# Preparation reordered, the maximum per 256 columns, later loads of results and a split wait at the end

**Profile.** One profiled execution on the slowest core, in us unless ns is written; L12 is line 12 of the kernel. 1 busy time (PEld: TensorE's weight loads), 2 busy tenths in 40 slices (PEclk: granted clock), 3 DMA queues, 4 the chain that ended last, 5 costly groups with the idle time before them and its releaser, 6 DMA issues.

```text
span 311.6 us, 6682 instructions
## 1 busy us (share of the span) xinstructions
PE 232.3 (75%) x1632; PEld 202.8 (65%) x1633; DVE 245.1 (79%) x934; ACT 206.6 (66%) x513; POOL 177.8 (57%) x188
## 2 busy tenths in 40 slices
PE   0554675779184989999998999899998987987400
PEld 0443432345034889898998989888998886987300
DVE  4499978765873687899998999989999888597333
ACT  4726376387993688778878787778787785675300
POOL 8528877877787755544533746527465263273640
PEclk9999999575669899999999999999999999798755
DMA  5944744112576888788767988889888999973299
GB/s 144 259 137 128 213 139 123 48 53 110 167 242 225 293 284 330 244 306 298 281 239 276 300 322 288 246 298 285 298 298 220 317 324 329 338 218 103 57 241 244
DMA packets 63352, 72.15 MB, mean 232 GB/s; under 512 B 12330, under 2 KB 51277, under 8 KB 63328
## 3 DMA queue, kind: packets, MB, share of 16 engines
q1 hardware_dynamic: 53840, 61.23, 59.5%
q0 software_dynamic: 8768, 10.63, 13.3%
q10 hardware_dynamic: 720, 0.02, 0.1%
HBM read 18.96 MB, written 12.75 MB: 102 GB/s over the span
## 4 chain that ended last, share of the span: by engine, by line
PE 38%; DVE 25%; ACT 13%; issue 11%; DMA 6%; SPq 3%; DVEq 2%; POOL 0%; ACTq 0%; POOLq 0%
PE bank L1138 8%; PE bank L1140 7%; PE bank L1139 7%; PE bank L1079 6%; DMA xnT<-expert_rows 3%; PE bank L1051 3%; DVE zl L990 2%; ACT rows L673 2%; PE bank L1183 2%; SPq L400 2%; ACT zh L678 2%; DVE rows L941 2%; DVE xl L986 2%; DVE rows L998 2%; PE bank L1088 2%
## 5 line engine op out<-in xcount | busy, mean ns | idle before, releaser
L544 POOL DMA_INDIRECT expert_rows<-rows,idx x78 | 84.7, 1086 | 91.8 <-DVE rows L998 73.8
L531 POOL DMA_INDIRECT slot_rows<-rows,posu x64 | 71.3, 1114 | 25.1 <-issue 18.6
L1138 PE MATMUL bank<-xh,w 128*128 128x256 f32 x156 | 47.8, 306 | 15.7 <-DVE xl L986 11.7
L673 ACT ACTIVATE rows<-bank,bst 128x256 f32<-128x256 f32 x78 | 32.7, 470 | 26.6 <-PE bank L1140 24.4
L1138 PE MATMUL bank<-zh,wgs 128*128 128x256 f32 x156 | 48.9, 313 | 0.6 <-DVE zl L990 0.6
L1183 PE MATMUL bank<-w3t,sh 128*128 x156 | 42.2, 336 | 6.2 <-issue 4.0
L1139 PE MATMUL bank<-zh,wgs 128*128 128x256 f32 x156 | 45.4, 291 | 0.0
L1140 PE MATMUL bank<-zl,wgs 128*128 128x256 f32 x156 | 45.2, 290 | 0.0
L661 ACT ACTIVATE rows<-bank,bst 128x256 f32<-128x256 f32 x78 | 32.7, 472 | 18.8 <-PE bank L1140 18.7
L1140 PE MATMUL bank<-xl,w 128*128 128x256 f32 x156 | 44.2, 283 | 0.0
L1139 PE MATMUL bank<-xh,w 128*128 128x256 f32 x156 | 44.1, 283 | 0.0
(11 more groups left out here) (169 smaller groups left out, 577.1 us busy)
## 6 DMA issues: line engine op xcount, KB each, us to landing
w<-wt SPq DMA_DIRECT2D x39, 512.0 KB, 3.6
wgs<-wt SPq DMA_DIRECT2D x39, 512.0 KB
rows<-slot_rows SPq DMA_DIRECT2D x39, 132.0 KB
mult<-L_ffn_w SPq DMA_DIRECT2D x24, 128.0 KB, 3.3
rows<-L_attn_x SPq DMA_DIRECT2D x8, 256.0 KB, 5.8
mult<-L_ffn_wg SPq DMA_DIRECT2D x8, 256.0 KB, 3.6
mult<-L_attn_x POOLq DMA_DIRECT2D x8, 256.0 KB, 7.3
gx<-expert_rows SPq DMA_DIRECT2D x8, 256.0 KB, 4.6
```

The lines of the kernel that those rows point to most:

```text
L531: g.indirect_dma_start(out=slots_dram, in_=rows[:, c, :], in_offset=None, out_offset=bass.IndirectOffsetOnAxis(ap=posu[:, c, k:k + 1], axi ...
L544: g.indirect_dma_start(out=ys_dram, in_=y[:, at.slot(0, RING), h, :], in_offset=None, out_offset=bass.IndirectOffsetOnAxis(ap=idx[:, at.sl ...
L673: last = a.activation(act[:, f, :], p_s2[:, f * BLK:(f + 1) * BLK], ACT.Silu, bias=bst[:, at.slot(-1, RING), 2 * KF + f:2 * KF + f + 1])
L1138: t.matmul(dst, w_hi, hi, start=start, stop=False)
```

**Starting point.**

| what | value |
| --- | --- |
| time, median of 3 runs | 315.32 us (313.21 to 316.1) |
| profiled execution: time; span | 313.3 us; 311.6 us |
| busy share of PE, DVE, ACT, POOL | 75%, 79%, 66%, 57% |
| chain that ended last: PE, DVE, ACT, issue, DMA | 38%, 25%, 13%, 11%, 6% |

**Computes.**

```python
xn = _layernorm(x, axis=-1)
x = x + _L0_attn_ref(xn, ...) + _L0_ffn_ref(xn, ...)
# _L0_attn_ref: block-diagonal gates, then a cumulative form of the recurrence
gate_x = jax.nn.sigmoid(block_diag_linear(x, ig_w, ig_b))
gate_a = jax.nn.sigmoid(block_diag_linear(x, ag_w, ag_b))
log_a = -8.0 * gate_a * jax.nn.softplus(a_param)
a = jnp.exp(log_a)
multiplier = jnp.sqrt(jnp.clip(1.0 - jnp.exp(2.0 * log_a), 1e-07))
normed_x = x * gate_x * multiplier
p_prefix = jnp.clip(exclusive_cumprod(a), 1e-07)
h = p_prefix * jnp.cumsum(normed_x / p_prefix, axis=1)
# _L0_ffn_ref: for each expert e, weighted by its share we of the top 2
z = (x @ w1[e] + b1[e]) * (x @ w2[e] + b2[e])
out = out + we[..., None] * (_silu(z @ wg[e] + bg[e]) @ w3[e] + b3[e])
```

**Change tried.** The gate products on TensorE move one or two chunks earlier (PRODUCTS), and ScalarE's part of them a chunk after (GATES); splits and statistics move too. The square roots stand behind the copy of block 0. The maximum of the recurrence, 128 columns in each step, becomes one of 256 columns after steps 11 to 14 of a batch's eight, and for the first batch four of them after step 2; the scan takes its start from the previous scan's last column. The results of chunks 0 to 3 are loaded behind the last block's weights; those of 4 to 6 wait for the last block with a row of theirs, chunk 7 alone for the last block of all. Stores are issued by ScalarE behind its loop.

```diff
--- before.py
+++ after.py
...
-GATES = ((), (), (0, 1), (2, 3), (4,), (5,), (6, 7), ())
-SPLITS = ((0,), (1, 2), (3,), (4,), (5,), (6,), (7,), ())
+SPLITS = ((0,), (1, 2), (3,), (4, 5), (6,), (7,), (), ())
+LOWS = ((0,), (1, 2), (3,), (4,), (5,), (6,), (7,), ())
+GATES = ((), (0,), (1, 2), (3,), (4,), (5,), (6, 7), ())
+PRODUCTS = ((0,), (1,), (2, 3), (4,), (5,), (6,), (7,), ())
+STATS = ((3, 4), (5, 6, 7), (), (), (), (), (), ())
...
-        p_logit, p_bT = bank[2][:, 0:CT * E], bank[3][:, 0:3 * KF * E]
+        p_logit, p_bT = bank[2][:, 0:CT * E], bank[5][:, 0:3 * KF * E]
...
-                if at.static and 0 <= at.plus(0) - LOOPED < EARLY:
-                    if at.plus(0) == LOOPED:
-                        for i in range(RING):
-                            sp.wait_ge(s_scat[i], 16 * HALVES * ((SETTLED + RING - 1 - i) // RING))
-                    fetch(at.plus(0) - LOOPED)
+                if at.static and LOOPED <= at.plus(0) < LOOPED + 2 * RING:
+                    n, i = divmod(at.plus(0) - LOOPED, RING)
+                    if n == 0 and i == 0:
+                        sp.wait_ge(s_until, 1)
+                    done.append(sp.value_load(until[0:1, n, i:i + 1], min_val=16 * HALVES * 5, max_val=16 * HALVES * 10))
...
-            orr = out.rearrange("b (c p) h -> p (b c) h", p=P)
-            acc = mult[:].rearrange("p (c h) -> p c h", h=P)
-
-            def give(n):
-                sp.wait_ge(s_sum, n + 1)
-                sp.dma_start(orr[:, n * CT:(n + 1) * CT, :], acc[:, n * CT:(n + 1) * CT, :]).then_inc(s_out, 16)
-
-            sp.wait_ge(s_until, 1)
-            for n in range(2):
-                give(n)
             for i in range(RING):
-                sp.wait_ge(s_scat[i], sp.value_load(until[0:1, i:i + 1], min_val=16 * HALVES * 8, max_val=16 * HALVES * 10))
-                sp.sem_inc(s_done, 1)
-            for n in range(EARLY, CHUNKS):
+                sp.wait_ge(s_scat[i], 16 * HALVES * ((SETTLED + RING - 1 - i) // RING))
+            for n in range(EARLY):
                 fetch(n)
-            for n in range(2, CHUNKS):
-                give(n)
-            sp.wait_ge(s_out, 16 * CHUNKS)
+            for first, end, counts in ((EARLY, CHUNKS - 1, done[:RING]), (CHUNKS - 1, CHUNKS, done[RING:])):
+                for i in range(RING):
+                    sp.wait_ge(s_scat[i], counts[i])
+                    sp.sem_inc(s_done, 1)
+                for n in range(first, end):
+                    fetch(n)
...
-                for n in ((3, 4), (5, 6), (7,))[g] if g < 3 else ():
+                for n in STATS[g]:
                     deviation(n)
-                if g == 1:
+                if g == 0:
                     eng.wait_ge(s_bT, 1)
                     eng.wait_ge(s_bclear, 2)
                     a.activation(ball[:, :, 0:3 * KF], p_bT.rearrange("p (k e) -> p e k", e=E), ACT.Copy).then_inc(s_ball, 1)
-                if g == 2:
+                if g == 1:
                     eng.wait_ge(s_edge, 1)
                     eng.wait_ge(s_half, 1)
                 for q in GATES[g]:
...
-            for b in range(BATCH):
-                part = slice(b * TIME, (b + 1) * TIME)
-                eng.wait_ge(s_m1, b + 1)
-                a.activation(mult[:, part], mult[:, part], ACT.Sqrt, scale=-0.25).then_inc(s_mult, 1)
-            a.activation(spt[:, 0:1], one[:], ACT.Silu)
...
-            steps(eng, step, range(-1, FIRST), range(LOOPED, NBLK + 2))
+            step(At(-1, BODY - 1))
+            for b in range(BATCH):
+                part = slice(b * TIME, (b + 1) * TIME)
+                eng.wait_ge(s_m1, b + 1)
+                a.activation(mult[:, part], mult[:, part], ACT.Sqrt, scale=-0.25).then_inc(s_mult, 1)
+            a.activation(spt[:, 0:1], one[:], ACT.Silu)
+            steps(eng, step, range(0, FIRST), range(LOOPED, NBLK + 2))
+
+            orr = out.rearrange("b (c p) h -> p (b c) h", p=P)
+            acc = mult[:].rearrange("p (c h) -> p c h", h=P)
+            for n in range(CHUNKS):
+                eng.wait_ge(s_sum, n + 1)
+                a.dma_start(orr[:, n * CT:(n + 1) * CT, :], acc[:, n * CT:(n + 1) * CT, :]).then_inc(s_out, 16)
+            eng.wait_ge(s_out, 16 * CHUNKS)
...
-                own.mark(v.tensor_scalar(quarters[:], left[:], queued[0:1, len(UPDATES):len(UPDATES) + 1], None, ALU.add))
+                own.mark(v.tensor_scalar(lastr[:], count[0:1, CHUNKS - 1:, :], -1.0, None, ALU.add))
+                own.sync()
+                own.mark(v.tensor_scalar(lastr[:], lastr[:], BLK.bit_length() - 1, None, ALU.arith_shift_right))
+                own.sync()
+                own.mark(v.tensor_copy(lastb[:], lastr[:]))
+                own.sync()
+                n = NEWEST[-1]
+                own.mark(v.tensor_tensor(lastp[:], lastb[:].unsqueeze(2).broadcast_to((1, 2, n, E)),
+                                         at_block[0:1, 0:n, :].unsqueeze(1).broadcast_to((1, 2, n, E)), ALU.is_equal))
+                own.sync()
+                own.mark(v.tensor_tensor(lastp[:], lastp[:], at_place[0:1, 0:n, :].unsqueeze(1).broadcast_to((1, 2, n, E)), ALU.mult))
+                own.sync()
+                own.mark(v.tensor_reduce(untilf[:], lastp[:].rearrange("p g i e -> p g (i e)"), axis=AX.X, op=ALU.max))
+                own.sync()
+                own.mark(v.scalar_tensor_tensor(quarters[:], untilf[:].unsqueeze(2).broadcast_to((1, 2, RING)), float(SETTLED),
+                                                left[:].unsqueeze(1).broadcast_to((1, 2, RING)), ALU.max, ALU.add))
                 own.sync()
...
-                for n in ((3, 4), (5, 6), (7,))[g] if g < 3 else ():
+                for n in STATS[g]:
...
-                for e in SPLITS[g]:
+                for e in LOWS[g]:
...
             table(len(UPDATES) - 1)
-            last_blocks()
...
-            def recur(at, part, batch):
-                n = at.plus(-FIRST) * 2 + 1
+            def recur(at, batch):
                 col = at.plus(-FIRST) * P + batch
                 now, prior = bass.ds(col + 1, P), bass.ds(col, P)
                 s = at.slot(-FIRST, 2)
-                if part == 0:
-                    v.tensor_tensor(decay[:, now], decay[:, now], xnT[:, prior], ALU.max).then_inc(s_attn, 1)
-                elif part == 1:
-                    eng.wait_ge(s_attn, n + 1)
-                    eng.wait_ge(s_Th, at.plus(1 - FIRST))
-                    v.tensor_tensor_scan(hb[:, s, :], decay[:, prior], gx[:, now], gx[:, bass.ds(col, 1)],
-                                         ALU.mult, ALU.add).then_inc(s_hb, 1)
-                elif part == 2:
-                    eng.wait_ge(s_hb, at.plus(1 - FIRST))
-                    v.tensor_copy(gx[:, bass.ds(col + P, 1)], hb[:, s, P - 1:P]).then_inc(s_attn, 1)
+                begin = gx[:, bass.ds(col, 1)] if at.u == FIRST else hb[:, 1 - s, P - 1:P]
+                eng.wait_ge(s_hb, at.plus(1 - FIRST))
+                eng.wait_ge(s_Th, at.plus(1 - FIRST))
+                v.tensor_tensor_scan(hb[:, s, :], decay[:, prior], gx[:, now], begin, ALU.mult, ALU.add).then_inc(s_hb, 1)
+
+            def holds(b, q):
+                part = columns(b, q)
+                prior = slice(part.start - 1, part.stop - 1) if isinstance(b, int) else bass.ds(b * PADT + q * QUARTER, QUARTER)
+                eng.wait_ge(s_clips, b * 4 + (q + 1))
+                eng.wait_ge(s_dec, b + 1)
+                v.tensor_tensor(decay[:, part], decay[:, part], xnT[:, prior], ALU.max).then_inc(s_holds, 1)
...
-                def beside(part):
-                    if at.scans():
-                        recur(at, part, batch)
-
-                beside(0)
...
-                beside(1)
+                if at.scans():
...
-                beside(2)
...
-                n, k = divmod(at.plus(-LOOPED - 2), 2) if at.static else (-1, 0)
-                if 0 <= n < EARLY:
-                    add_rows(n, k, (gx, xnT)[k])
-
+            step(At(-1, BODY - 1))
             for q in range(4):
                 clips(0, q)
-            for j in range(-1, FIRST):
+            for j in range(FIRST):
                 step(At(j // BODY, j % BODY))
+                if j == 0:
+                    last_blocks()
                 if j == 1:
                     for q in range(4):
                         inputs(0, q)
-            eng.wait_ge(s_dec, BATCH)
-            eng.sem_inc(s_attn, 1)
+                if j == 2:
+                    for q in range(4):
+                        holds(0, q)
+            eng.sem_inc(s_hb, 1)
             rows_free(eng, 6, CHUNKS)
             assert TIME // P == BODY
             with eng.Fori(0, BATCH - 1) as b:
                 eng.wait_ge(s_clips, b * 4 + 4)
                 eng.wait_ge(s_input, b * 4 + 4)
+                eng.wait_ge(s_holds, b * 4 + 4)
                 for u in range(FIRST, FIRST + BODY):
                     step(At(b, u), b)
                     if u < FIRST + 4:
                         clips(b + 1, u - FIRST)
```

(43 more changed lines are left out.)

**Predicted.** Three stages were bound differently: the preparation by TensorE's gate products, the loop by VectorE as busy as TensorE, the end by late loads and stores. Gains 6 + 0 + 5 + 3 + 4 = 18 us off 315.3 gave 297 us, between 288 and 308.

**Effect.** Change in run time: -4.5%.

The changed kernel takes 300.82 us (median of 4 runs, 299.82 to 301.24) against 315.04 us for the kernel before on the same chip: ratio 0.955, 95% interval 0.950 to 0.960. It is faster by 14.2 us; the forecast was 297 us, between 288 and 308. The profiled execution took 300.62 us, its span is 298.7 us, 12.9 us less than before.

A forecast was written before the change was run, and what follows sets the result against it.

The forecast's parts named there:

- the zero in the preparation: Preparation: square roots behind the first block's copy free some 3 us, first maxima and longer last-block count cost as much: 0.
- the 5 us in the loop: Loop: VectorE loses 13.8 us of maxima and copies, 6.7 us come back; 7 us left, 5 counted.
- The 6 us for the gate products: Preparation: first eight gate products leave TensorE's chain, last eight shrink to four; 8.4 us possible, 6 taken.
- The early loads: Result loads queued among the weights delay one block's biases (4.89 us to arrive); behind the last weights, 3 us saved.
- the end: Behind the loop: 8 us saved if chunks 4 to 6 need not wait, some 10 us remaining; otherwise nothing; 4 taken.
- The way to a slower kernel: TensorE waits at chunk 0 for gate matrix and biases, shifting preparation and dispatch back: about 320 us; slower 0.06.

**Why the prediction held in sum, and which of its steps missed.**

The prediction was 297 us, a gain of 18; the kernel gained 14.2 us (0.955, interval 0.950 to 0.960). Three causes of about equal size make the gain, each tried by putting it back alone: the gate products a chunk ahead (4.9 us of span), the loads of early results behind the last weights (4.2 us) and the split wait at the end (4.5 us, of which 3.4 in the stretch that it touches). Two steps of the sum failed: the zero in the preparation, which cost 2.6 us, and the 5 us in the loop, which came to 0.8. The 6 us for the gate products came near with half of their reason wrong. The early loads and the end had the right mechanism and were off by 1.2 and 0.5 us. These misses go both ways, so that the sum came out nearer than its steps is in part luck. Blocks are timed below by the start of VectorE's tile xl, which TensorE needs to start a block; block 38 is the last.

- **The preparation: "6 us" from the gate products.** The forecast let the first eight products leave the chain of waits and the last eight shrink to four. Putting back their order costs 4.9 us, but the first eight did not leave. In the kernel before, two groups of four stand in the chain between them; they are shown first (start, duration, what), then all groups of the changed kernel's chain:

```profile
55.38 3.63 PE bank L1079 x4
...
64.00 3.26 PE bank L1079 x4
```

```profile
37.56 6.08 PE bank L1105 x8
...
56.02 3.61 PE bank L1105 x4
...
69.82 3.61 PE bank L1105 x4
```

  Eight products still stand in the chain at chunk 2, for 6.08 us, where it was 5.34. What left the chain is a group of four (3.26 us) and half of the last eight (6.19 to 3.61 us). In all 18.4 us of gate products stood in the chain before and 13.3 us after; with the order put back it is 18.9 us.
- **The preparation: "0" from the square roots, the count of last blocks and the first maxima.** This step failed: with the gates in their old order, block 8 comes 2.6 us later than in the kernel before. The forecast took the square roots behind the first block's copy as a gain of 3 us, which the other two use up. In the changed kernel ScalarE finishes its squares at 82.7 us and idles 3.74 us, until 86.48 us, because the first block's transposes stand behind 20 warm-up products on TensorE, whose results nobody reads. The chain has them as:

```profile
80.19 6.03 PE bank L1146 x20
```

  It takes the roots after that copy, so the second block comes 8.1 us behind the first, where it came 4.2 us behind before. Putting the roots ahead again brings block 8 forward by only 0.6 us, since TensorE's low clock then falls on another block. In the changed kernel TensorE has no product for 6.23 us ahead of its second block, whose first stage takes 2.70 us up to its transposes where it took 1.50 before. With the roots ahead it has none for 4.33 us ahead of its first block, whose first stage takes 2.70 us where it took 1.49. From the first block to 105 us the products stand at the low clock's 0.21 us for 3.2 us in the kernel before, for 4.6 in the changed one and for about 6 with the roots ahead. An estimate from these rows, at 0.21 against 0.12 us per product, is that with the roots ahead the clock still takes about 1.2 us more than before the change; no run changed the clock alone. The four maxima of the first batch cost 0.9 us between blocks 1 and 8, measured by putting the maximum back into every step. The count of last blocks cost nothing: behind it VectorE waits 0.92 us for ScalarE. So 0.6 us for the roots, 0.9 for the maxima and the estimate of 1.2 for the clock make up the 2.6 us within what the stages repeat.
- **The loop: "7 us of VectorE, of which I count 5".** This step failed. Putting the maximum and the copy back in every step left the time at 300.62 us (ratio 0.961, interval 0.955 to 0.967, which overlaps that of the changed kernel) and the span at 299.2 us, 0.5 us more: 0.8 us more from block 8 to 32, 0.9 us less from block 1 to 8. VectorE's busy time in the stretch from 8 to 32 differs by 1.75 us, though the instructions taken out and put in differ by 4.9 us there when their records are added up. The forecast added them up so, but the records overlap: the copy of 0.14 us at 198.22 us is followed by the next instruction at 198.31 us. More to the point, TensorE was busy 107.9 of the 115.0 us, and its waits in the kernel before set a bound that the forecast did not look for:

```profile
PE bank L1138 <- DVE xl L986: 4.7, 15, 0.4
PE bank L1183 <- issue: 1.7, 3, 0.7
```

  These are all of TensorE's waits from block 8 to 32 in the kernel before (total, times, longest). By them, relieving VectorE could bring about 4.7 us at most in this stretch. The wait for xl with the maximum back in every step, then in the changed kernel:

```profile
PE bank L1164 <- DVE xl L1009: 5.1, 17, 0.4
```

```profile
PE bank L1165 <- DVE xl L1007: 4.1, 11, 0.4
```

  The relief took 1.0 us out of this wait, and the stretch became 0.8 us shorter. The other 1.2 us by which it is shorter than in the kernel before have no shown cause.
- **The early loads: "3 us".** The forecast had the loads of results among the weights hold up one block's biases. The mechanism was right and the size too small. The last four blocks went from 23.3 to 17.6 us, 5.6 us. With the loads alone put back among the weights they take 22.5 us: TensorE waits 3.8 us for biases, and the first stage behind the longer wait takes 2.70 us at the low clock, where the next block's takes 1.46 us. Behind the loop, where fewer loads are left, 1.3 us come back, so that the whole costs 4.2 us. The forecast counted one late bias tile; two were late, and in a queue worked in order everything behind the loads moves. Its 4.89 us are the time from issue to landing, and not TensorE's wait, which was 3.3 us for both tiles in the kernel before. Whether the order of the queue or the added bytes on the transfer engines make them late was not tried alone.
- **The end: "8 us if chunks 4 to 6 need not wait, 0 if they do; I take 4".** They need not: their loads left at 276.13 us, 8.1 us ahead of chunk 7's. With the split taken back the stretch behind block 38 takes 33.2 us, against 29.8 with it and 32.8 before: 3.4 us, and not 8. That the 4 came near is luck: the condition for the 8 was met in full, and the 8 did not come. From chunk 7's loads to the end it took 14.4 us, not the 10 that were worked out. The input is added to chunk 7 by a transfer that GpSimd issues behind all its scatters, and VectorE waited 4.0 us for it. The chain has it as:

```profile
286.70 7.80 DMA mult<-L_attn_x
```

- **The way to a slower kernel** (TensorE held at chunk 0 by the gate matrix and the biases) did not come: none of TensorE's waits up to 40 us is for them, and its first transposes start at 10.41 us in the chain, against 10.30 before. The eight products at chunk 2 start 1.6 us later than the same place before, and the preparation's gate products end 4.6 us earlier (73.4 against 78.0 us).

The runs on which the parts rest undo one part each, and parts undone alone need not add up: 4.9, 4.2 and 4.5 us, less 2.6 us lost in the rest of the preparation, plus 2 us in the loop that were not assigned wholly, stand against 12.9 us of span.

**What to carry to other kernels.**

When an engine is to be relieved, first read how long the engine that sets the pace waits for it in that stretch: here TensorE waited 4.7 us in 115, and the work taken off VectorE brought 0.8 us. A queue that is worked in order delays everything behind what is put in it, so transfers that nobody needs yet belong behind the last that somebody waits for: here the loads of four chunks among the weights cost 4.2 us. A reordering that frees one engine early gains only if what stands next on the other engines, here the warm-up products, has moved along.

**What the runs showed of the hardware.**

TensorE's granted clock fell around stretches where it had little to do. Windows of the changed kernel (PE busy and count, granted clock, DMA share, GB/s):

```profile
92.00:96.00 4.00, 0.07 (x1) 0.72 0.70 236
96.00:100.00 4.00, 4.00 (x19) 0.50 0.19 59
280.00:290.00 10.00, 1.28 (x10) 0.57 1.20 287
```

After the transposes that ended at 89.70 us TensorE had no product until 95.93 us, and the next block's first stage ran at half clock, the 1.2 GHz level: a product of 256 columns every 0.21 us, against 0.12 us at full clock in the loop. The Trainium skill, page "TensorE: Matmul & The Clock Gate", section "Wait — 56ns, not 53.3ns?", gives a start-to-start of the columns divided by 1.2 GHz when cold and by 2.4 GHz plus 2.5 ns when warm; an estimate from it is 213 and 109 ns for 256 columns. The trace agrees at the low clock; at the full one its products start 113 to 118 ns apart, some 4 to 8% more than the estimate, and the measurement decides.

From 280 to 290 us the transfers' share, 1.20, is the highest of the changed kernel's windows of 10 us: loads of results from SyncE, stores from ScalarE and the input's addition from GpSimd run at once, and the addition of 256 KB takes 7.8 us, against 5.5 us for such an addition in the median of the run. The Trainium skill, page "Trainium Kernel Development and Optimization", section "Key Constraints", says that transfers issued from these three queues run on the same 16 engines and interleave; the trace agrees: from 268 to 299 us the queues of SyncE, ScalarE and GpSimd took 54.0, 24.3 and 21.8% of the 16 engines' span side by side.
